# Group norm and linear attention: each chunk moved by four transfers of one row group instead of one over four

**Profile.** One profiled execution on the slowest core, in us unless ns is written; L12 is line 12 of the kernel. 1 busy time (PEld: TensorE's weight loads), 2 busy tenths in 40 slices (PEclk: granted clock), 3 DMA queues, 4 the chain that ended last, 5 costly groups with the idle time before them and its releaser, 6 DMA issues.

```text
span 3057.9 us, 26442 instructions
## 1 busy us (share of the span) xinstructions
PE 1756.0 (57%) x11092; PEld 641.1 (21%) x11092; DVE 955.0 (31%) x1120; ACT 282.6 (9%) x614; POOL 570.7 (19%) x1116
## 2 busy tenths in 40 slices
PE   2784665755647556474564745647446574465770
PEld 1331211212112121131211312113122131221210
DVE  2342232323333333233232322323223232232350
ACT  1110100101001011010010100101001010010100
POOL 1230120301203012030130301303013030130320
PEclk9886675866758567585685866768568585675895
DMA  2212122122221222212212122121221212212122
GB/s 106 110 62 106 78 87 106 61 106 82 84 106 60 106 86 81 106 59 105 91 75 106 62 106 93 75 106 60 106 96 71 106 62 106 98 68 105 61 106 102
DMA packets 68839, 271.71 MB, mean 89 GB/s; under 512 B 2416, under 2 KB 2416, under 8 KB 68720
## 3 DMA queue, kind: packets, MB, share of 16 engines
q1 hardware_dynamic: 68720, 270.02, 21.9%
HBM read 135.79 MB, written 134.22 MB: 88 GB/s over the span
## 4 chain that ended last, share of the span: by engine, by line
DMA 62%; SPq 15%; PE 11%; DVE 5%; issue 2%; ACT 2%; DVEq 0%; ACTq 0%
DMA X<-in_x_dram 47%; DMA out_dram<-X 15%; SPq L233 8%; SPq L211 7%; PE ps_p L541 6%; DVE X L723 3%; DVE bn L692 2%; PE ps_ring L595 1%; ACT q_rows L405 1%; ACT k_rows L400 1%; PE ps_misc L500 1%; PE ps_ring L575 1%; PE ps_misc L523 0%; PE ps_misc L516 0%; PE ps_misc L508 0%
## 5 line engine op out<-in xcount | busy, mean ns | idle before, releaser
L692 DVE BATCH_NORM_STATS2 bn<-X 128x6 f32<-128x512 f32 x512 | 328.5, 684 | 1539.1 <-DMA X<-in_x_dram 1539.0
L595 PE MATMUL ps_ring<-q_rows,VK 64*32 64x512 f32 x3936 | 378.1, 835 | 714.6 <-DVE X L723 713.6
L541 PE MATMUL ps_p<-X,W_fold 32*128 32x512 f32 x4096 | 669.1, 758 | 17.0 <-ACT q_rows L405 17.0
L565 PE MATMUL ps_S<-xT,kT 128*64 128x512 f32 x1024 | 374.9, 841 | 115.4 <-DVE xT L700 104.3
L723 DVE TENSOR_TENSOR X<-ps_ring,X 128x1024 f32<-128x1024 f32 x246 | 298.8, 1215 | 153.8 <-PE ps_ring L595 153.8
L700 DVE STREAM_TRANSPOSE xT<-X 128x1024 f32<-128x1024 f32 x256 | 312.3, 1231 | 84.8 <-PE ps_S L565 84.7
L274 POOL TENSOR_SCALAR e<-bn 128x16 f32<-128x16 f32 x64 | 13.3, 208 | 1632.9 <-ACT neg_mean L347 1632.9
L308 POOL TENSOR_SCALAR X<-X,scale_a,beta 128x1024 f32<-128x1024 f32 x256 | 301.7, 1197 | 42.2 <-issue 42.2
L541 PEld LDWEIGHTS ps_p<-X,W_fold 32*128 32x128 f32 x4096 | 212.8, 225 | 397.1 <-issue 364.2
L500 PE MATMUL ps_misc<-bn,group_mean 128*128 128x4 f32 x512 | 102.7, 324 | 310.7 <-DVE bn L692 310.7
L595 PEld LDWEIGHTS ps_ring<-q_rows,VK 64*32 64x32 f32 x3936 | 50.8, 121 | 954.5 <-DVE X L723 930.1
(11 more groups left out here) (65 smaller groups left out, 507.5 us busy)
## 6 DMA issues: line engine op xcount, KB each, us to landing
X<-in_x_dram SPq DMA_DIRECT2D x256, 512.0 KB
out_dram<-X SPq DMA_DIRECT2D x256, 512.0 KB
X<-in_L_conv_Wv_dram SPq DMA_DIRECT2D x1, 1024.0 KB, 23.3
bv_all<-in_L_conv_bv_dram SPq DMA_DIRECT2D x1, 256.0 KB, 13.6
X<-in_L_conv_Wq_dram SPq DMA_DIRECT2D x1, 128.0 KB, 2.5
X<-in_L_conv_Wk_dram SPq DMA_DIRECT2D x1, 128.0 KB, 2.7
b_raw<-in_L_conv_bq_dram SPq DMA_DIRECT2D x1, 0.2 KB, 8.4
b_raw<-in_L_conv_bk_dram SPq DMA_DIRECT2D x1, 0.2 KB, 3.5
```

The source lines that it names most:

```text
L541: mm = nc.tensor.matmul(ps_p[:, r, :], W_fold[r * Q:(r + 1) * Q, g, :], X[p % 2][r * Q:(r + 1) * Q, g, h * TN:(h + 1) * TN], start=(g == 0 ...
L565: nc.tensor.matmul(ps_S[e * D:(e + 1) * D, :], k[:, i % FILL, e * D:(e + 1) * D], xT[n % XTS][:, e, :], start=((h, i) == (0, 0)), stop=((h ...
L595: nc.tensor.matmul(banks[r * Q:(r + 1) * Q, h, :], VK[h * D:(h + 1) * D, g * Q:(g + 1) * Q], q_rows[p % 2][h * D:(h + 1) * D, r, :], start ...
L692: last = nc.vector.bn_stats(bn[:, g, h, :], X[p % 2][:, g, h * TN:(h + 1) * TN])
```

**Starting point.**

- median of three runs: 3056.49 us (3055.82 to 3057.55)
- the profiled execution: 3059.6 us, span 3057.9 us
- busy: PE, DVE, POOL, ACT: 1756.0, 955.0, 570.7, 282.6 us
- DVE, waits of the statistics (L692) for loads of x: 1539.1 us
- PE, waits of the output products (L595) for results (L723): 714.6 us
- main transfer queue: 68,720 packets, 270.02 MB, 21.9% of 16 engines' span
- HBM: 135.79 MB read, 134.22 MB written
- chain that ended last: DMA 62%, transfer queue (SPq) 15%, PE 11%, DVE 5%
- granted TensorE clock, mean: 0.711

**Reference program.**

```python
xf = gn(x).reshape(b, c, n)                       # c = 512, n = 4096
q = einsum('bcn,dc->bdn', xf, Wq) + bq            # d = 64
k = einsum('bcn,dc->bdn', xf, Wk) + bk
v = einsum('bcn,oc->bon', xf, Wv) + bv
vk = einsum('bcn,bdn->bcd', v, k)
out = x + gamma * einsum('bcd,bdn->bcn', vk, q) + gn(x)
```

**Patch.** A chunk is loaded and stored by four transfers of 32 partitions x 4 KB (128 KB), one for each row group, where one transfer of four row groups x 32 channels x 4 KB moved all of it. The loads go through the row groups in the order 0, 2, 1, 3, the stores in the order 2, 0, 3, 1. Bytes, row lengths and the order of chunks stay; each wait for a chunk counts four completions instead of one.

```diff
-            def rows(dram, p, g):
-                return dram[p, g].rearrange("j (r n) -> r j n", r=R)
-
-            def chunk(p, g):
-                return X[p % 2][:, g, :]
+            def rows(dram, p, g, r):
+                return dram[p, g, :, r * QN:(r + 1) * QN]
+
+            def chunk(p, g, r):
+                return X[p % 2][r * Q:(r + 1) * Q, g, :]
 
             def load(p, g):
-                sp.dma_start(chunk(p, g), rows(x_v, p, g)).then_inc(s_x[p % 2][g], 16)
+
+                for r in (0, 2, 1, 3):
+                    sp.dma_start(chunk(p, g, r), rows(x_v, p, g, r)).then_inc(s_x[p % 2][g], 16)
+
+            def store(p, g):
+                for r in (2, 0, 3, 1):
+                    sp.dma_start(rows(out_v, p, g, r), chunk(p, g, r)).then_inc(s_y[g], 16)
...
                     if g < G:
                         sp.wait_ge(s_done, (p - 1) * G + g + 1)
-                        sp.dma_start(rows(out_v, p - 1, g), chunk(p - 1, g)).then_inc(s_y[g], 16)
+                        store(p - 1, g)
                     if p + 1 < IMAGES and g >= LOAD_LAG:
-                        sp.wait_ge(s_y[g - LOAD_LAG], p * 16)
+                        sp.wait_ge(s_y[g - LOAD_LAG], p * R * 16)
                         load(p + 1, g - LOAD_LAG)
...
             def statistics(p, g):
-                dve.wait_ge(s_x[p % 2][g], (p // 2 + 1) * 16)
+                dve.wait_ge(s_x[p % 2][g], (p // 2 + 1) * R * 16)
```

More of the change, by code:

```diff
@@ L232, in _ @@
                         sp.wait_ge(s_done, (p - 1) * G + g + 1)
-                        sp.dma_start(rows(out_v, p - 1, g), chunk(p - 1, g)).then_inc(s_y[g], 16)
+                        store(p - 1, g)
                     if p + 1 < IMAGES and g >= LOAD_LAG:
-                        sp.wait_ge(s_y[g - LOAD_LAG], p * 16)
+                        sp.wait_ge(s_y[g - LOAD_LAG], p * R * 16)
                         load(p + 1, g - LOAD_LAG)
             for g in range(G):
-                sp.wait_ge(s_y[g], IMAGES * 16)
+                sp.wait_ge(s_y[g], IMAGES * R * 16)
         @block.gpsimd
```

**Forecast.** Transfers were taken to bound the kernel, then their issue: an image falls from 193.6 to 113 us, fourteen images save 1,120 us and the ends about 80 us, so 3,056 - 1,200 is about 1,860 us (1,680 to 2,060).

**Effect.** Faster: a run takes 46.5% less time than it did.

The kernel takes 1634.65 us (median of four runs, 1628.29 to 1641.87) where it took 3056.23 us beside it: a ratio of 0.535, 95% interval 0.533 to 0.537.

What follows compares the result with a forecast made beforehand.

Steps and rivals of the forecast that it cites:

- the number of DMA engines that a transfer runs on: Loads and stores of x: four row groups outermost fit four busy engines; 32 rows outermost should spread over all sixteen.
- the price of an issue: Transfer queue, stretch storing one image and loading another: eight issues per chunk at 0.62 us, 4.96 us instead of 9.66 us.
- The ends of the run: First fill and the two stretches that only store: about 80 us more gained, since compute soon takes over there.
- Compute fits below the issues: Vector engine, per chunk: result, half a transpose and statistics take 1.23 + 0.62 + 1.29 = 3.1 us, below the issues.
- The rival that would have made it slower: Transfer queue: packets set the pace, 4.78 us stay, added issues cost some 60 us an image; about 3,950 us; slower 0.03.

**Why the direction was right and the time too high.**

**The main cause: the number of DMA engines that a transfer runs on.** The forecast said that the old transfers, with four row groups outermost, used four of sixteen engines, and that 32 rows outermost would use all. This is shown. With the four transfers kept at 128 KB, but their side in DRAM walked as 4 x 8 channels, so that four engines served each, the kernel took 3041.67 us in one run (3057.59 us before the change); with a single transfer of 512 KB a chunk on sixteen engines it took 1543.93 us. (In both, rows land in other partitions; the work is the same.) The split into four is only the way by which the changed kernel gets an outermost dimension that spreads. The page shows the spread as well: packets under 512 B went from 2,416 to 33,136, and the difference of 30,720 is 2,048 x 16 - 512 x 4, one for each engine of each transfer. The DMA engines' busy share fits it, 0.25 of sixteen before and 0.26 with four engines restored, against 0.82 after, in the last chunks of a stretch with loads and stores. The Trainium skill, "DMA: Bandwidth & Descriptors", section "Why a DMA increments its semaphore by 16 and not by 1", states the rule: a transfer takes the largest number of engines up to 16 that divides the outermost dimensions of both its sides. By that rule four were used before and sixteen after, and the packet counts of all six traces (before, after and four experiments) agree.

**The step that failed: the price of an issue.** The forecast took 0.57 us from the transfer of a weight matrix with 64 rows, added a gap of 0.05 us, and had eight issues of 0.62 us, 4.96 us a chunk, pace the stretch with loads and stores, so that an image would take 113 us. That the issues pace it is right for most of the stretch: with eight transfers of 64 KB a chunk an image took 151.4 us, and the kernel 2424.38 us, while with one transfer of 512 KB it took 93.9 us. But a transfer of 32 rows of 4 KB holds the queue for 0.42 us (median of the 1,024 loads, and of the 1,024 stores) and the next follows 0.04 us later, so that each costs 0.47 us: 3.74 us a chunk. No row of the kernel before has so short an issue of x: the shortest there took 0.52 us. The price alone was worth 16 x (4.96 - 3.74) = 19.5 us an image. With the measured one the forecast's own sum, 16 chunks, 27.4 us from the last statistics to the next store and 7 us for the first stores and a landing, gives 16 x 3.74 + 34.4 = 94 us; measured are 99.4 us. The 5 us between lie behind the last issue. From an image's first store to the end of its last load's issue the queue took 66.9 us (mean of 14), which is 16 x 3.74 + 7, and from the last statistics to the next store it stayed at about 27 us; but some 5 us passed between the two, while the last loads landed and their statistics had their turn. In all an image was charged 13.6 us too much. Fourteen images gained 14 x (192.4 - 99.4) = 1,302 us where the forecast had 1,120 us: about 180 of the 225 us by which the time was missed.

**The ends of the run were undervalued.** The first fill and the stretches that only store were to give about 80 us. The first store moved from 199.29 to 146.49 us, 53 us earlier, and the time from the first store of image 14 to the end of the span fell from 3057.9 - 2892.2 = 165.7 us to 1634.3 - 1538.1 = 96.2 us, 69.5 us less: 122 us together, the other 42 us. In these last stretches too the engines' busy share had been 0.25 of sixteen (window 2960 to 3058 us), and after the change it was 0.62 (1538 to 1634 us).

**Compute fits below the issues: right, but only just.** The forecast had 3.1 us of VectorE's work for a chunk, and no term for TensorE. With one transfer a chunk on sixteen engines, where the statistics waited for loads for only 4 us in all, results with statistics between them came every 3.21 us (627.62 to 656.54 us, nine steps); after the change they came every 3.87 us (658.27 to 693.07 us, nine steps). The single transfer saves six issues a chunk and 91 us; that run's transfers are also larger and their rows lie contiguously in DRAM, which was not told apart. TensorE has little to spare as well: after the change it was busy for 46.67 of 53 us of a stretch with loads and stores, and with the single transfer it has 68% of the chain that ended last. Its granted clock rose without being touched, from 0.71 to 0.93 in the mean, as the waits for loads went, and its projection matmuls fell from 758 to 637 ns; what that alone is worth wasn't measured apart.

**The rival that would have made it slower** had the pace belong to the packets, with three more issues for each old transfer on top, some 3,950 us. The packets over 512 B are the same in number, 68,720 - 2,416 = 66,304 before and 99,440 - 33,136 = 66,304 after, and those of a chunk's store and load now pass in 3.74 us instead of 9.64 us.

**What to carry to other kernels.**

Look at the engines' share beside the rate: a transfer queue that is held all the time at 0.25 of sixteen engines, as in the two kernels here whose transfers ran on four, points to transfers on four of them, and the outermost dimension of its two sides is where to look. Choose an access pattern whose outermost dimension is a multiple of sixteen on both sides, and then make the transfers as few as the layout allows, since each issue took 0.47 us of the queue here whether it moved 64 or 128 KB. The price of an issue is read from transfers of the same shape; where there is none, the range has to allow for it.

**What the runs showed of the hardware.**

- On four engines an issue was dearer. With four transfers of 128 KB on four engines, four issues that the engines did not yet hold back took 2.66 us, 0.63 us each with gaps of 0.04 us, and none of that run's 2,048 took less than 0.615 us (the shortest of 512 KB on four engines, in the kernel before, took 0.52 us); on sixteen engines the median for the same size was 0.42 us. The pattern on four engines also has one more dimension in DRAM, so the spread is not the only difference. The Trainium skill, in the section named above, says that the issuing sequencer itself writes the semaphore increments of engines that take no part; that this makes the difference is an inference that no run here isolates.
- Size, shape or place in the program counts too: the two weight transfers of 64 rows at the start were held 0.56 and 0.58 us in the kernel after, and with single transfers of 512 KB on sixteen engines a store took 0.33 us and a load 0.43 us (medians). Why wasn't tested.
- The same bytes kept the engines busy for longer. The main queue's packets took 21.9% of sixteen engines over 3057.9 us before (670 us) and 55.1% over 1634.3 us after (900 us) for the same data. On sixteen engines it rose with the number of transfers: 751 us with 512 of them (48.7% of 1541.2 us), 900 us with 2,048, and 1,257 us with 4,096 (51.9% of 2422.7 us). Why the packets took longer wasn't tested. So a busy share doesn't tell how near the bytes are to a limit: single transfers of contiguous rows moved 294 GB/s at 0.83, those of 128 KB 252 GB/s at 0.82.
